# Expert stage of a token tower: bias product in one float32r matmul over 96 rows, layer norm by batch-norm statistics and ScalarE, new order of four engines

## The chip, the cores and the metric

One core of one Trainium2 chip runs the kernel. The metric is the device time of one execution in microseconds (us); lower is better. Before the change three executions took 694.46, 696.66 and 697.06 us, median 696.66. The profiled execution took 696.69 us.

## What is computed

The input is 128 sequences of 128 token ids. A first part turns ids into rows of 64 values (a gather, a small projection, a mean over equal earlier tokens). Attention with 4 heads of 64 is added to them. The last part, the one that changes, is a mixture of 8 experts over a layer norm, on each of 128 x 128 rows. Cut down, with the constants left out:

```python
def _layernorm(x): return (x - mean(x)) / sqrt(var(x) + 1e-5)

def _L0_ffn_ref(x, gamma, beta, Wr, br, W1, b1, W2, b2):
    xn = (x - mu) * rsqrt(var + 1e-5) * gamma + beta        # a second norm, of the normalised rows
    logits = xn @ Wr + br                                   # 8 experts
    w = softmax(top_k(logits, 2))                           # two of them get a weight, the other six 0
    y = sum over e of w[e] * (gelu(xn @ W1[e] + b1[e]) @ W2[e] + b2[e])
h = h + _L0_ffn_ref(_layernorm(h), ...)                     # 64 -> 128 -> 64, all experts computed
```

So the output of the experts splits into a weighted sum of second-layer products and the bias product w @ b2.

## The kernel before, in words

Work goes in 32 groups (NG) of 4 sequences (GB). Token position is the partition, so `resid[T, B, C]` holds all rows in SBUF from the first part to the end, and a group is a slice of 4 x 64 columns of it. Each engine runs its own list of instructions, written out by hand, and semaphores tie them together (`sweeps`, line 261): 35 attention steps, then expert steps up to step 36; the last five attention steps carry the first five expert steps (-2 to 2) behind them. Steps 4 to 29 of either kind are a hardware loop with two steps in its body. Inside `expert_step(k)` the names `k`, `k-1`, `k-2`, `k-3`, `k-4` are the groups that a step works on, in different phases. Most tiles exist twice (`ring`).

One group goes through the expert stage like this:

- Layer norm. POOL adds the attention's output bias to `resid` (L373). VectorE sums the rows (`hsum`, L1009) and scales the sum to `nmean` (L1014). POOL centres (`xc`, L379) and squares (`sq`, L386); VectorE sums the squares (`vsum`, L1019) and makes `var` (L1027); POOL raises it to -0.5 (`rstd`, L394); VectorE multiplies (`xn`, L1036, and a fifth copy of the first sequence, L1038). The factor (1 + eps)/64 and eps squared in L1027 fold the two norms that follow each other into one.
- TensorE transposes `xn` in 4 pieces (`turn_x`, L539). ScalarE applies gamma and beta on the way out, once in float32 (`xT`, L761) and once rounded to float32r (`xhi`, L766). VectorE takes the difference `xlo` (`x_low`, L1044).
- Logits are a float32 matmul (L551). Thirteen small VectorE operations (`route_...`, L933 to L986) find the two best experts; ScalarE's tanh (L821) and five small POOL operations (L398 to L419) make the weights `wfull` (128 x 32).
- `first_layer` (L652) is 12 float32r matmuls per pair of calls, in three terms (hi x hi, lo x hi, hi x lo) on two halves of the array; ScalarE applies Gelu (L816), 8 times 128x512. `second_layer` (L663) is a float32 product, 16 matmuls per sequence, which the trace shows as 32 records.
- `turn_weights` (L671) transposes `wfull` into 32 rows, ScalarE copies them (`wT`, L826), and `weigh_biases` (L676) multiplies them with `b2_diag`, a 32 x 256 block diagonal of b2, in float32; the trace shows two records. VectorE adds `resid` (`add_base`, L1049), multiplies second-layer output by weights (`mix`, L993) and sums over experts with that base as ninth column (`mix_sum`, L1003). SyncE stores each group.

PSUM is full: the transposes of `xn`, the transposed weights and the bias product share the bank `psM1`, so `turn_x` waits for `add_base` of two groups before, and `turn_weights` waits for `xhi`.

At the start ScalarE's queue issues the loads of all weights (L712 to L734), the last of them the four small blocks of `b2_diag`; VectorE splits w1 into its two float32r parts in attention step 1 (L1074, L1076) once all have landed.

## Time and profile before

| | |
|---|---|
| median of 3 executions | 696.66 us (694.46 to 697.06) |
| profiled execution, device time | 696.69 us |
| its span from first to last instruction | 694.9 us |
| TensorE matmul busy | 646.1 us, 93% |
| TensorE weight load busy | 493.1 us, 71% |
| VectorE busy | 600.3 us, 86% |
| ScalarE busy | 490.6 us, 71% |
| POOL (GpSimd) busy | 288.2 us, 41% |
| chain of waits that ended last, by engine | PE 73%, ACT 14%, issue 7%, DVE 2% |

The busy time of an engine is the time in which the profiler saw at least one of its instructions run. Two instructions that follow each other on one engine overlap in part, so what an instruction costs its engine is the distance from its start to the start of the next one, which is less than its own length. The timeline view gives both: the start, the length (for merged instructions the length of the run, with xN behind), and in brackets the idle time before it and who ended it. The last 1.8 us of the device time lie outside the span.

### The profile page before, as it was taken

The numbers are of one execution on the slowest core, as the hardware profiler recorded it, in microseconds if no ns is written. First come the engines' busy times: TensorE is split into PE (matmuls) and PEld (weight loads), VectorE is DVE, ScalarE is ACT, GpSimd is POOL, SyncE is SP. The second block draws the span as 40 slices with busy tenths as digits, with TensorE's granted clock in tenths as the row PEclk, the third lists the DMA queues.
The fourth block names the chain that finished last, engine by engine and source line by source line (L and its number), as shares of the span: only waits on it lengthen the run. The fifth ranks groups of instructions, "written<-read, shape, count | busy, mean of one in ns | idle before, by whom it ended". The sixth has DMA issues, their size and how long they took to land.

```text
span 694.9 us, 28258 instructions
## 1 busy us (share of the span) xinstructions
PE 646.1 (93%) x9473; PEld 493.1 (71%) x9473; DVE 600.3 (86%) x1983; ACT 490.6 (71%) x1187; POOL 288.2 (41%) x571
## 2 busy tenths in 40 slices
PE   4599999999999999999998699999999999999996
PEld 3367676767767667676766477778877788777885
DVE  4578888888888888888885479999999999999997
ACT  0177888787788878788887567667776666776672
POOL 2436344343433434343355434444444444444410
PEclk9999999999999999999999689999999999999999
DMA  5211111111111111111100000000000000000001
GB/s 128 79 39 45 38 44 37 48 44 38 42 38 47 39 43 44 38 44 36 28 2 1 1 2 18 15 15 15 15 15 15 15 8 15 15 15 15 17 18 25
DMA packets 45410, 20.77 MB, mean 30 GB/s; under 512 B 40610, under 2 KB 41250, under 8 KB 45378
## 3 DMA queue, kind: packets, MB, share of 16 engines
q1 hardware_dynamic: 40626, 19.12, 11.2%
q10 hardware_dynamic: 4704, 1.10, 0.8%
q8 instruction: 19, 0.31, 0.2%
q0 software_dynamic: 48, 0.13, 0.2%
q14 instruction: 13, 0.11, 0.1%
HBM read 16.05 MB, written 4.29 MB: 29 GB/s over the span
## 4 chain that ended last, share of the span: by engine, by line
PE 73%; ACT 14%; issue 7%; DVE 2%; POOL 1%; DMA 1%; ACTq 0%; DVEq 0%; POOLq 0%
PE psO L663 17%; PE psS L505 9%; ACT prob L744 9%; PE psT L514 8%; PE psS L652 8%; PE psT L652 6%; PE psM L595 5%; PE psM L605 5%; PE psO L527 3%; ACT probT L752 3%; PE psM L676 3%; PE psM L539 3%; PE psM L551 2%; PE psM L565 2%; ACT xt L772 2%
## 5 line engine op out<-in xcount | busy, mean ns | idle before, releaser
L744 ACT ACTIVATE prob<-psS,nmax 128x128 f32<-128x128 f32 x512 | 139.8, 392 | 1.4 <-DVE nmax L912 1.4
L663 PEld LDWEIGHTS psO<-w_sb,hT 128*64 128x64 f32 x4096 | 124.8, 138 | 16.6 <-issue 11.2
L663 PE MATMUL psO<-w_sb,hT 128*64 128x64 f32 x4096 | 133.7, 224 | 0.8 <-DVE prod L993 0.8
L816 ACT ACTIVATE hT<-psS,b_sb 128x512 f32<-128x512 f32 x128 | 81.0, 687 | 65.8 <-PE psS L652 65.6
L912 DVE TENSOR_REDUCE nmax<-psS 128x4 f32<-128x512 f32 x128 | 85.0, 686 | 37.5 <-PE psS L505 37.3
L752 ACT COPY probT<-psT 128x512 f32<-128x512 f32 x128 | 79.7, 623 | 45.6 <-PE psT L514 45.6
L1003 DVE TENSOR_REDUCE yout<-prod 128x64 f32<-128x576 f32 x128 | 95.5, 747 | 0.1
L514 PE MATMUL psT<-ident,prob 128*128 128x128 f32 x512 | 84.3, 287 | 9.0 <-ACT prob L744 8.8
L993 DVE TENSOR_TENSOR prod<-psO,wfull 128x512 f32<-128x512 f32 x128 | 87.8, 687 | 2.5 <-PE psO L663 2.3
L527 PE MATMUL psO<-u,probT 128*64 128x65 f32 x2048 | 81.8, 227 | 3.9 <-DVE onorm L922 1.9
L527 PEld LDWEIGHTS psO<-u,probT 128*64 128x64 f32 x2048 | 68.4, 138 | 18.1 <-issue 8.0
L514 PEld LDWEIGHTS psT<-ident,prob 128*128 128x128 f32 x512 | 54.0, 141 | 37.7 <-issue 20.9
L816 ACT ACTIVATE hT<-psT,b_sb 128x512 f32<-128x512 f32 x128 | 80.4, 681 | 0.0
L505 PE MATMUL psS<-z,xt 64*128 64x256 f32 x512 | 70.2, 393 | 0.0
L352 POOL TENSOR_TENSOR heads<-onorm 128x256 f32<-128x256 f32 x64 | 46.6, 728 | 55.2 <-DVE onorm L922 44.5
L428 POOL TENSOR_TENSOR var<-moments,eps_ln 128x4 f32<-128x4 f32 x32 | 6.6, 205 | 142.8 <-DVE moments L1112 142.8
L505 PEld LDWEIGHTS psS<-z,xt 64*128 64x128 f32 x512 | 47.5, 189 | 23.0 <-issue 18.9
L904 DVE SCALAR_TENSOR_TENSOR rel<-ids,key,causal 128x128 bf16<-128x128 int32 x128 | 50.8, 400 | 4.3 <-DVE halves L1102 4.1
L1120 DVE TENSOR_SCALAR xn<-resid,moments,rstd 128x64 f32 (+1 forms) x160 | 50.5, 380 | 2.0 <-POOL rstd L431 2.0
L394 POOL TENSOR_TENSOR rstd<-var,minus_half 128x4 f32<-128x4 f32 x32 | 32.6, 1019 | 46.2 <-DVE var L1027 42.4
L922 DVE TENSOR_TENSOR onorm<-psO,rden 128x512 f32<-128x512 f32 x64 | 44.3, 692 | 4.7
L595 PE MATMUL psM<-xt,m_w 64*128 64x512 f32 x128 | 37.1, 656 | 10.3 <-ACT xt L772 8.2
(141 smaller groups left out, 1209.5 us busy)
## 6 DMA issues: line engine op xcount, KB each, us to landing
ids<-x_ids SPq DMA_DIRECT2D x32, 256.0 KB, 3.3
pe_rows<-table SPq DMA_DIRECT2D x128, 48.0 KB, 1.7
out<-yout SPq DMA_DIRECT2D x32, 128.0 KB, 2.0
qkv<-w_qkv ACTq DMA_DIRECT2D x2, 192.0 KB, 4.5
w_f<-w ACTq DMA_DIRECT2D x2, 128.0 KB
w_sb<-w ACTq DMA_DIRECT2D x1, 256.0 KB
table<-emb_tab SPq DMA_DIRECT2D x1, 96.0 KB, 4.7
x_int<-x_ids SPq DMA_DIRECT2D x1, 64.0 KB, 1.8
```

The lines of the kernel that those rows point to most:

```text
L505: last = pe.matmul(S[r][:, 2 * q * T:2 * (q + 1) * T], xt[par][half:half + C, tok:tok + T], z[par][half:half + C, own:other + 1:other - ow ...
L514: last = pe.transpose(PT[q][:, h * T:h * T + T], prob[q][:, h, :], ident[:])
L527: last = pe.matmul(O[q][t:t + 64, h * (C + 1):(h + 1) * (C + 1)], probT[q][:, h, t:t + 64], u[par][:, b, h, :], start=True, stop=True)
L595: last = pe.matmul(M[1 - p][:], m_w[half:half + C, p * 2 * C:(p + 1) * 2 * C], xt[r][half:half + C, :], start=True, stop=True)
L652: done = pe.matmul(banks[d][:], w[half:half + C, p, :], x[r][half:half + C, :], start=first, stop=last)
L663: last = pe.matmul(Y[b % 2][t:t + 64].rearrange("p (c e) -> p e c", e=E)[:, e, :], hT[r][:, e, tok + t:tok + t + 64], w2_sb[:, e, :], star ...
L744: last = act.activation(prob[q][:, 2 * p + r, :], S[r][:, (2 * q + p) * T:(2 * q + p + 1) * T], ACT.Exp, bias=nmax[r][:, q, p:p + 1])
L752: act.copy(probT[q][:], PT[q][:].rearrange("p (h i) -> p h i", h=HEADS)).then_inc(s_pt, 1)
L816: act.activation(hT[r][:, e, :], L[e % 4][:], ACT.Gelu, bias=b1_sb[:, e:e + 1]).then_inc(b_gelu, 1)
L912: dve.tensor_reduce(nmax[r][:], S[r][:].rearrange("p (q h j) -> p q h j", q=2, h=2), AX.X, ALU.max, negate=True).then_inc(s_nmax, 1)
L993: dve.tensor_tensor(prod[r][:, b, :, 0:E], Y[q][:].rearrange("p (c e) -> p c e", e=E), wfull[r][:, b, :].unsqueeze(1).broadcast_to([T, C, ...
L1003: dve.tensor_reduce(yout[r][:, b, :], prod[r][:, b], AX.X, ALU.add).then_inc(b_final, 1)
```

## The change

The bias product becomes float32r. `wfull` is written three times side by side (128 x 96), so its transpose has 96 rows: rows 0 to 31 and 64 to 95 keep the rounded weight, rows 32 to 63 are turned into the weight's remainder by a new VectorE subtraction (`weights_low`). `b2_part` holds b2 rounded in rows 0 to 63 and its remainder in rows 64 to 95, so one matmul over 96 rows gives hi x hi + lo x hi + hi x lo. `b2_diag` needs 12 small loads in place of 4.

The layer norm takes the form that the attention part uses: VectorE's `bn_stats` (4) and `bn_aggr` (4) per group give mean and variance, POOL adds epsilon and raises to -0.5, VectorE makes `shift` = -mean x rstd, and ScalarE writes `xn` in five Identity activations with scale and bias. Gone are `hsum`, `nmean`, `xc`, `sq`, `vsum`, `ln_variance` and `ln_normalise`. (The epsilon is now added once, to the variance.)

All four compute engines get a new order in `expert_step`: on TensorE `weigh_biases` moves from the end of a step to behind the next step's first two `first_layer` calls; ScalarE's list is turned round, with the five activations between the last Gelu of one group and the first of the next; `x_low` and the first half of the routing move on VectorE from the step of the logits to the following one; POOL does epsilon and power in the same step as the statistics.

```diff
         w2_sb = sb("w2_sb", [H, E, C])
-        b2_diag = sb("b2_diag", [GB * E, GB * C])
+        b2_diag = sb("b2_diag", [3 * GB * E, GB * C])
+        b2_part = sb("b2_part", [3 * GB * E, GB * C], F32R)
...
         hmul = ring("hmul", [T, GB, E])
-        wfull = ring("wfull", [T, GB, E])
-        wT = ring("wT", [GB * E, T])
+        wfull = ring("wfull", [T, 3, GB, E])
+        wT = ring("wT", [3 * GB * E, T], F32R)
...
         HALVES = (0, 64)
-        FFN_LOADED = 16 * (11 + GB)
+        FFN_LOADED = 16 * (11 + 3 * GB)
...
                 pool.tensor_tensor(dst, dst, b_out_bc[:].unsqueeze(1).broadcast_to([T, GB, C]), ALU.add).then_inc(b_biased, 1)
-            def centre(g, r):
...
-            def squares(g, r):
...
+            def add_epsilon(g, r):
+                if at(g, 0):
+                    pool.wait_ge(s_xn, NG)
+                pool.wait_ge(b_moments, g + 1)
+                ge(pool, b_rstd, g - 1)
+                pool.tensor_tensor(var[r][:], moments[r][:, :, 1], eps_ln[:], ALU.add).then_inc(b_var, 1)
...
                 pool.wait_ge(b_hmul, g + 1)
-                pool.tensor_tensor(wfull[r][:], hmul[r][:], hot2[r][:], ALU.add).then_inc(b_w, 1)
+                pool.tensor_tensor(wfull[r][:], hmul[r][:].unsqueeze(1).broadcast_to([T, 3, GB, E]),
+                                   hot2[r][:].unsqueeze(1).broadcast_to([T, 3, GB, E]), ALU.add).then_inc(b_w, 1)
...
             def expert_step(k, par):
                 opp = 1 - par
-                if live(k - 1):
-                    inverse_deviation(k - 1, opp)
-                if live(k):
-                    centre(k, par)
-                    squares(k, par)
+                if live(k):
+                    add_epsilon(k, par)
+                    inverse_deviation(k, par)
                 if live(k - 2):
...
                     hot_difference(k - 2, par)
+                    spread_weight(k - 2, par)
                 if live(k + 2):
...
                 if live(k - 2):
-                    spread_weight(k - 2, par)
...
                     pe.wait_ge(s_w1, 2)
+                    pe.wait_ge(s_b2_part, 2)
...
                 ge(pe, b_xhi, g + 2 if live(g + 1) else 0)
-                pe.transpose(Wb[0:GB * E, 256:256 + T], wfull[r][:], ident[:]).then_inc(bpe_wT, 1)
+                pe.transpose(Wb[0:3 * GB * E, 256:256 + T], wfull[r][:], ident[:]).then_inc(bpe_wT, 1)
             def weigh_biases(g, r):
-                pe.wait_ge(b_wT, g + 1)
-                pe.matmul(Wb[:, 0:GB * C], wT[r][:], b2_diag[:], start=True, stop=True).then_inc(bpe_yb, 1)
+                pe.wait_ge(b_wlow, g + 1)
+                pe.matmul(Wb[:, 0:GB * C], wT[r][:], b2_part[:], start=True, stop=True).then_inc(bpe_yb, 1)
...
                 if live(k - 3):
+                    weigh_biases(k - 3, opp)
...
                 if live(k - 1):
...
                 if live(k - 3):
...
                     second_layer(k - 3, 3, opp)
-                if live(k - 2):
-                    weigh_biases(k - 2, par)
...
             act.wait_ge(s_b2z, 1)
-            for b in range(GB):
-                act.dma_start(b2_diag[b * E:b * E + E, b * C:b * C + C], b2).then_inc(s_ld_ffn, 16)
+            for part in range(3):
+                for b in range(GB):
+                    row = (part * GB + b) * E
+                    act.dma_start(b2_diag[row:row + E, b * C:b * C + C], b2).then_inc(s_ld_ffn, 16)
...
                 act.copy(probT[q][:], PT[q][:].rearrange("p (h i) -> p h i", h=HEADS)).then_inc(s_pt, 1)
+            def normalise_rows(g, r):
+                act.wait_ge(b_shift, g + 1)
+                ge(act, bpe_d, g - 1)
+                for slot in range(GB + 1):
+                    b = slot % GB
+                    last = act.activation(xn[r][:, slot, :], resid[:, bass.ds(g * GB + b, 1), :].rearrange("p o c -> p (o c)"),
+                                          ACT.Identity, scale=rstd[r][:, b:b + 1], bias=shift[r][:, b:b + 1])
+                last.then_inc(b_xn, 1)
...
             def take_weights(g, r):
...
                 ge(act, bpe_yb, g - 1)
-                act.copy(wT[r][:], Wb[0:GB * E, 256:256 + T]).then_inc(b_wT, 1)
+                act.copy(wT[r][:], Wb[0:3 * GB * E, 256:256 + T]).then_inc(b_wT, 1)
             def expert_step(k, par):
                 opp = 1 - par
+                if live(k - 3):
+                    activate(k - 3, 5, opp)
+                    take_weights(k - 3, opp)
+                    activate(k - 3, 6, opp)
+                    activate(k - 3, 7, opp)
+                if live(k - 1):
+                    normalise_rows(k - 1, opp)
                 if live(k - 2):
...
                     activate(k - 2, 2, par)
+                    squash_gap(k - 2, par)
                     activate(k - 2, 3, par)
-                    squash_gap(k - 2, par)
                 if live(k - 1):
...
                 if live(k - 2):
                     activate(k - 2, 4, par)
-                    activate(k - 2, 5, par)
-                    take_weights(k - 2, par)
-                    activate(k - 2, 6, par)
-                    activate(k - 2, 7, par)
...
                 dve.tensor_tensor(prod[r][:, b, :, 0:E], Y[q][:].rearrange("p (c e) -> p c e", e=E),
-                                  wfull[r][:, b, :].unsqueeze(1).broadcast_to([T, C, E]), ALU.mult).then_inc(b_prod, 1)
+                                  wfull[r][:, 0, b, :].unsqueeze(1).broadcast_to([T, C, E]), ALU.mult).then_inc(b_prod, 1)
...
                 dve.tensor_reduce(yout[r][:, b, :], prod[r][:, b], AX.X, ALU.add).then_inc(b_final, 1)
-            def ln_sum(k, par):
...
-            def ln_mean(k, par):
...
-            def ln_square_sum(k, par):
...
-            def ln_variance(k, par):
...
+            def ln_ready(g):
+                dve.wait_ge(b_biased, g + 1)
+            def ln_halves(g, r):
+                for b in range(GB):
+                    last = dve.bn_stats(halves[r][:, b, :], resid[:, bass.ds(g * GB + b, 1), :].rearrange("p o c -> p (o c)"))
+                last.then_inc(b_halves, 1)
+            def ln_halves_done(g):
+                if at(g, 0):
                     dve.wait_ge(s_rstd, NG)
-                ge(dve, b_rstd, k - 1)
-                dve.wait_ge(b_vsum, k + 1)
-                dve.tensor_scalar(var[par][:], vsum[par][:], (1.0 + EPS_LN) / C, EPS_LN ** 2, ALU.mult, ALU.add) \
-                   .then_inc(b_var, 1)
-            def ln_normalise(k, par):
...
+                dve.wait_ge(b_halves, g + 1)
+                ge(dve, b_shift, g - 1)
+            def ln_moments(g, r):
+                for b in range(GB):
+                    last = dve.bn_aggr(moments[r][:, b, :], halves[r][:, b, :])
+                last.then_inc(b_moments, 1)
+            def ln_shift(g, r):
+                if at(g, 0):
                     dve.wait_ge(pe_d, NG)
-                dve.wait_ge(b_rstd, k + 1)
-                ge(dve, bpe_d, k - 1)
-                dve.tensor_tensor(xn[par][:, 0:GB, :], xc[par][:], rstd[par][:].unsqueeze(2).broadcast_to([T, GB, C]),
-                                  ALU.mult)
-                dve.tensor_scalar(xn[par][:, GB, :], xc[par][:, 0, :], rstd[par][:, 0:1], None, ALU.mult).then_inc(b_xn, 1)
+                ge(dve, b_xn, g - 1)
+                dve.wait_ge(b_rstd, g + 1)
+                dve.scalar_tensor_tensor(shift[r][:], moments[r][:, :, 0], -1.0, rstd[r][:], ALU.mult, ALU.mult) \
+                   .then_inc(b_shift, 1)
...
                 dve.tensor_tensor(xlo[r][:], xT[r][:], xhi[r][:].bitcast(F32), ALU.subtract).then_inc(b_xs, 1)
+            def weights_low(g, r):
+                mid = slice(GB * E, 2 * GB * E)
+                dve.wait_ge(b_wT, g + 1)
+                dve.tensor_tensor(wT[r][mid], Wb[mid, 256:256 + T], wT[r][mid].bitcast(F32), ALU.subtract).then_inc(b_wlow, 1)
...
                 dve.tensor_tensor(w1_lo[:], w1_f[:], w1_hi[:].bitcast(F32), ALU.subtract).then_inc(s_w1, 1)
+                low = slice(2 * GB * E, 3 * GB * E)
+                dve.tensor_copy(b2_part[:], b2_diag[:]).then_inc(s_b2_part, 1)
+                dve.wait_ge(s_b2_part, 1)
+                dve.tensor_tensor(b2_part[low], b2_diag[low], b2_part[low].bitcast(F32), ALU.subtract).then_inc(s_b2_part, 1)
...
             def expert_step(k, par):
                 opp = 1 - par
+                if live(k - 4):
+                    mix_sum(k - 4, 0, par)
+                    mix_sum(k - 4, 1, par)
+                if live(k):
+                    ln_ready(k)
+                if live(k - 2):
+                    route_logits(k - 2, par)
+                if live(k):
+                    ln_halves(k, par)
+                if live(k - 2):
+                    route_top(k - 2, par)
+                    x_low(k - 2, par)
+                    route_equal(k - 2, par)
+                if live(k - 4):
+                    mix(k - 4, 2, par)
+                if live(k - 2):
+                    route_rank(k - 2, par)
+                if live(k - 3):
+                    weights_low(k - 3, opp)
+                if live(k):
+                    ln_halves_done(k)
+                if live(k - 2):
+                    route_best(k - 2, par)
+                if live(k):
+                    ln_moments(k, par)
+                if live(k - 2):
+                    route_hot(k - 2, par)
+                if live(k - 4):
+                    mix(k - 4, 3, par)
                 if live(k - 2):
                     route_rest(k - 2, par)
                 if live(k - 4):
                     mix_sum(k - 4, 2, par)
                 if live(k - 2):
                     route_top2(k - 2, par)
-                if live(k - 1):
-                    ln_normalise(k - 1, opp)
-                if live(k - 2):
-                    route_equal2(k - 2, par)
                 if live(k - 3):
                     add_base(k - 3, opp)
                 if live(k - 2):
+                    route_equal2(k - 2, par)
+                if live(k - 4):
+                    mix_sum(k - 4, 3, par)
+                if live(k - 2):
                     route_rank2(k - 2, par)
+                if live(k):
+                    ln_shift(k, par)
+                if live(k - 2):
+                    route_best2(k - 2, par)
                 if live(k - 3):
                     mix(k - 3, 0, opp)
                 if live(k - 2):
-                    route_best2(k - 2, par)
-                if live(k - 4):
-                    mix_sum(k - 4, 3, par)
-                if live(k - 2):
                     route_hot2(k - 2, par)
                 if live(k - 3):
-                    mix_sum(k - 3, 0, opp)
-                if live(k + 1):
-                    ln_sum(k + 1, opp)
-                if live(k):
-                    ln_square_sum(k, par)
-                if live(k - 3):
                     mix(k - 3, 1, opp)
-                if live(k - 1):
-                    route_logits(k - 1, opp)
-                    x_low(k - 1, opp)
-                    route_top(k - 1, opp)
-                if live(k):
-                    ln_variance(k, par)
-                if live(k - 1):
-                    route_equal(k - 1, opp)
-                if live(k - 3):
-                    mix_sum(k - 3, 1, opp)
-                if live(k - 1):
-                    route_rank(k - 1, opp)
-                if live(k - 3):
-                    mix(k - 3, 2, opp)
-                if live(k - 1):
-                    route_best(k - 1, opp)
-                if live(k + 1):
-                    ln_mean(k + 1, opp)
-                if live(k - 1):
-                    route_hot(k - 1, opp)
-                if live(k - 3):
-                    mix(k - 3, 3, opp)
             def handover():
                 pass
```

## Rows read from the trace of the kernel before

**Rows 1.** Busy time of each engine (x records), granted clock, 420 to 550 us

```profile
420.00:550.00 130.00, 130.00 (x2344) 103.85 (x2340) 129.11 (x417) 90.67 (x171) 57.80 (x128) 1.00 0.06 14
```

**Rows 2.** Timeline of PE: start us, length us, instruction; step starts, and one step's rows

```profile
413.06 0.50 PE L652 MATMUL psS<-xhi,w_hi 64*128 64x512 f32 x2
...
508.26 0.50 PE L652 MATMUL psS<-xhi,w_hi 64*128 64x512 f32 x2
...
509.85 0.62 PE L551 MATMUL psM<-wr_diag,xT 128*128 128x16 f32 x4
510.34 0.28 PE L671 MATMUL psM<-ident,wfull 128*32 128x128 f32 x1
...
512.57 0.69 PE L676 MATMUL psM<-b_diag,wT 32*128 32x256 f32 x2
513.20 0.50 PE L652 MATMUL psS<-xhi,w_hi 64*128 64x512 f32 x2
...
676.94 0.50 PE L652 MATMUL psS<-xhi,w_hi 64*128 64x512 f32 x2
```

**Rows 3.** Timeline of DVE, the operations that go and their neighbours

```profile
505.89 0.42 DVE L1036 TENSOR_TENSOR xn<-xc,rstd 128x256 f32<-128x256 f32 x1
506.23 0.25 DVE L1038 TENSOR_SCALAR xn<-xc,rstd 128x64 f32<-128x64 f32 x1
...
509.23 0.41 DVE L1009 TENSOR_REDUCE hsum<-resid 128x4 f32 x1
...
509.88 0.68 DVE L993 TENSOR_TENSOR prod<-psO,wfull 128x512 f32<-128x512 f32 x1
...
511.38 0.16 DVE L1027 TENSOR_SCALAR var<-vsum 128x4 f32<-128x4 f32 x1
511.57 0.19 DVE L944 TENSOR_TENSOR eq<-lg,top 128x32 f32<-128x32 f32 x1
```

**Rows 4.** Timeline of DVE in the attention stage: its batch-norm operations

```profile
204.67 0.60 DVE L1102 BATCH_NORM_STATS2 halves<-resid 128x6 f32 x4
...
205.69 0.37 DVE L1112 BATCH_NORM_AGGREGATE moments<-halves 128x2 f32<-128x6 f32 x4
```

**Rows 5.** Timeline of ACT, one expert step, behind eight exponentials of attention

```profile
201.68 2.18 ACT L744 ACTIVATE prob<-psS,nmax 128x128 f32<-128x128 f32 x8
...
508.37 0.78 ACT L761 ACTIVATE xT<-psM,beta,gamma 128x512 f32<-128x512 f32 x1 [0.69 <-PE psM L539]
509.05 0.77 ACT L766 ACTIVATE xhi<-psM,beta,gamma 128x512 fp32r<-128x512 f32 x1
509.71 1.26 ACT L816 ACTIVATE hT<-psS,b_sb 128x512 f32<-128x512 f32 x2
510.85 0.24 ACT L826 COPY wT<-psM 32x128 f32<-32x128 f32 x1
...
514.21 1.26 ACT L816 ACTIVATE hT<-psS,b_sb 128x512 f32<-128x512 f32 x2 [1.97 <-PE psS L652]
```

**Rows 6.** Timeline of POOL, last of the weights' five operations, same step

```profile
510.04 0.25 POOL L419 TENSOR_TENSOR wfull<-hmul,hot 128x32 f32<-128x32 f32 x1 [0.17 <-POOL hmul L412]
```

**Rows 7.** Timeline at the handover: POOL's last residual add and power, PE behind it

```profile
393.08 0.45 POOL L360 TENSOR_TENSOR resid<-resid,attn 128x128 f32<-128x128 f32 x1
393.49 1.02 POOL L394 TENSOR_TENSOR rstd<-var,minus_half 128x4 f32<-128x4 f32 x1
...
395.95 1.11 PE L539 MATMUL psM<-ident,xn 128*128 128x128 f32 x4 [3.06 <-DVE xn L1038]
```

**Rows 8.** Timeline of ACT and its queue at the start of the kernel

```profile
17.12 1.73 ACTq L734 DMA_DIRECT2D b_diag<-b  x4
25.93 0.59 ACT L772 COPY xt<-psM 128x512 f32<-128x512 f32 x1 [18.61 <-PE psM L584]
```

**Rows 9.** Timeline of DVE in attention step 1, where expert weights are split

```profile
29.79 0.39 DVE L1074 CAST w_hi<-w_f 128x512 fp32r<-128x512 f32 x1
...
31.81 1.21 DVE L1120 TENSOR_SCALAR xn<-resid,moments,rstd 128x64 f32<-128x64 f32 x5 [0.64 <-POOL rstd L431]
```

More of the change, by code:

```diff
@@ L140, in build_program @@
         rcnt = ring("rcnt", [T, GB])
-        hsum = ring("hsum", [T, GB])
-        nmean = ring("nmean", [T, GB])
-        xc = ring("xc", [T, GB, C])
-        sq = ring("sq", [T, GB, C])
-        vsum = ring("vsum", [T, GB])
+        shift = ring("shift", [T, GB])
         var = ring("var", [T, GB])
@@ L218, in build_program @@
             sem(f"a_{n}") for n in ("pe_dots", "nmax", "exp", "pe_t", "pt", "pe_v", "rden", "on", "attn", "h1"))
-        (b_hsum, b_nmean, b_xc, b_sq, b_vsum, b_var, b_rstd, b_xn, bpe_d, b_xT, b_xhi, b_xs) = (
-            sem(f"b_{n}") for n in ("hsum", "nmean", "xc", "sq", "vsum", "var", "rstd", "xn", "pe_d", "xT", "xhi", "xs"))
+        (b_halves, b_moments, b_var, b_rstd, b_shift, b_xn, bpe_d, b_xT, b_xhi, b_xs) = (
+            sem(f"b_{n}") for n in ("halves", "moments", "var", "rstd", "shift", "xn", "pe_d", "xT", "xhi", "xs"))
         (bpe_lg, b_lg, b_top, b_eq, b_rank, b_best, b_hot1, b_rest, b_top2, b_eq2, b_rank2, b_best2, b_hot2,
@@ L230, in build_program @@
         s_heads2 = sem("a_heads2")
-        b_whalf = sem("b_whalf")
+        b_whalf, b_wlow, s_b2_part = sem("b_whalf"), sem("b_wlow"), sem("b2_part")
         s_store = [sem("store_a"), sem("store_b")]
```

18 lines of the change are left out of this document (removed).

## The prediction

> **What bounds the kernel now.** I read the page first, then the busy time by stretch, then the timelines of the single engines over one expert step. In the expert stage PE is busy all of the time, at full clock, and DVE for 129.11 of 130 us; ACT is busy for 90.67 and POOL for 57.80 [rows 1]. So two engines run at their limit and two have room. A step begins with a first layer: from the one at 413.06 to the one at 676.94 us, 29 steps on, (676.94 - 413.06)/29 = 9.10 us [rows 2]. PE shows no gap in it, so PE sets the 9.10. DVE's own need is 9.10 x 129.11/130 = 9.04. Both must shrink if a step is to shrink: that is the question here.
>
> **PE, per step.** The bias product is two float32 records and holds PE from 512.57 to 513.20, 0.63 us [rows 2]. It becomes one float32r record of 256 columns. The nearest row for that type is the first layer: 12 matmuls of 512 columns, two at a time on half the array, from 508.26 to 509.85, so 0.265 a pair [rows 2]. Half the columns would be 0.13, the lower bound; one record of today's product costs 0.31, the upper. I take 0.24, nearer the upper, since a matmul that stands alone between other kinds hides nothing of its turnaround. The weights' transpose loads 96 columns in place of 32 and streams the same 128; bounds 0 and 0.10, taken 0.03. PE: 9.10 - 0.63 + 0.24 + 0.03 = 8.74 (8.60 to 8.88). Of its place: it now waits for `weights_low`, with the second layer queued behind it, but the transpose that it hangs on lies 2.0 us of second layer (to 512.57) and 1.59 us of first layer ahead [rows 2].
>
> **DVE, per step.** Costs are distances between starts. Removed: `hsum` and, behind it, `vsum`, 509.88 - 509.23 = 0.65; `var` 511.57 - 511.38 = 0.19, and its twin `nmean` (same form) 0.19; `xn` 0.34, and its fifth piece 0.25 less the 0.09 by which neighbours overlap, 0.16. Sum 1.53 [rows 3]. Added: four statistics 0.60 - 0.09 = 0.51 and four aggregates 0.37 - 0.09 = 0.28 [rows 4]; `shift`, one 128x4 operation, 0.10 (0.07 to 0.19). `weights_low` reads PSUM over 128 columns; between the 128x512 multiplication (0.68) and a 128x32 one (0.19) [rows 3] its length is 0.29. If it overlaps its neighbours it costs 0.20, if on neither side, with a semaphore's wait, 0.42; I take 0.33, the middle. DVE: 9.04 - 1.53 + 0.89 + 0.33 = 8.73 (8.60 to 8.91).
>
> One form of instruction is new in this stage. In this trace all steady expert operations of DVE start at partition 0 and overlap by some 0.09 [rows 3]; `weights_low` starts at partition 32, and no row shows such a one. The Trainium skill, VectorE: DVE Perf Modes, section "Two Vector instructions with no wait between them", says that an instruction whose operands start in another group of 32 partitions than those of the one before is held until all earlier ones are finished. By that both this operation and the next lose their overlap and the upper bound above holds; the sum for DVE would be 8.82.
>
> **ACT, per step.** ACT needs 9.10 x 90.67/130 = 6.35 [rows 1], and its free time lies in two waits, of 1.97 and 0.69 us [rows 5]. It gets five Identity activations of 128x64 with scale and bias. An exponential of 128x128 with bias alone costs 2.18/8 = 0.27, a Gelu of 128x512 (510.85 - 509.71)/2 = 0.57, Identity of 128x512 with both operands 509.71 - 509.05 = 0.66 [rows 5]. So 64 columns with both: 0.27, less 64 x (0.57 - 0.27)/384 = 0.05, plus 0.09, is 0.31; bounds 0.20 and 0.66. Five are 1.5; ACT needs 7.9 of some 8.8. They fall into the 1.97 gap between two groups' Gelus [rows 5]; if they run over it, the 0.69 wait ahead of `xT` takes the rest. On the path: 0. No table load: `xT` is Identity already and stands beside Gelu.
>
> **POOL, per step.** `xc` and `sq` go, a 128x4 addition comes; `wfull` writes 96 columns for 32, between 0 and 0.50 more than its 0.25, taken 0.15. It ends at 510.29 and the transpose starts at 510.34 [rows 2, 6]: just in time, so the extra could be felt. But `hot2`, from which the weights follow, no longer has a sum of the old group between itself and the first `mix`, and `hmul` no longer stands behind the output bias. Cost 0, and up to 0.3 a step if that gains nothing. POOL's power (1.02 [rows 7]) now has to lie between `moments` and `shift`, where DVE has one multiplication of 0.6 and three long operations more; behind `shift` would queue the next `mix`.
>
> **Step.** PE 8.74 and DVE 8.73 are level. Before, PE's 9.10 stood 0.06 above DVE's need with no wait; two equal lists that trade data five times a step will lose a little, 0.03. Forecast 8.77, saving 0.33; 29 steps: -9.6 us.
>
> **Handover.** PE stood idle for 3.06 us for the transpose of group 1, behind DVE's `xn`, behind a power that POOL ran only after its last residual adds, 393.49 [rows 7]. Now that power is one step earlier on POOL, ahead of those adds. What is late next: `x_low` of group 0, which moves behind the last attention sums on DVE, with the logits' addition and a maximum (0.1 each), the statistics 0.51 and its own 128x512 (about the 0.6 of a multiplication of that size, [rows 3]) ahead of the first layer: 1.4 us. 3.06 - 1.4 = 1.6 or so; taken -1.5, bounds -3 (TensorE's clock, down at the handover, comes back sooner) and +1 (the five activations for group 0 queue behind attention's exponentials).
>
> **Start.** Eight more loads on ACT's queue cost 8 x 0.43 = 3.5 us; the four end at 18.85, so the twelve at 22.3, and ACT's first work is at 25.93 [rows 8]. The split of w1 that needs all loads is at 29.79 [rows 9]. Splitting b2 there adds a copy and a 32-row subtraction, some 0.5 us, ahead of a wait of 0.64 for POOL [rows 9]: 0. If the loads landed over 7 us later than they are issued, attention step 1 would slip. The larger memset and SyncE's list: 0. The tail does the same eight mixes and sums after the last first layer: 0.
>
> **Sum.** -9.6 - 1.5 = -11.1. The profiled execution took 696.69 (span 694.9, 1.8 outside it), the median 696.66, so the two stand level: **685.6 us**.
>
> **Rivals.**
> - *DVE alone sets the step, `weights_low` held on both sides.* For: DVE is within 1% of its limit, and no row shows that form. Against: nothing in rows. with its upper bound DVE needs 8.82, and 8.85 a step: -7.3 - 1.5 = 687.9. Chance 0.16. By the Trainium skill's rule above this is what would come.
> - *The product is no cheaper as one record over 96 rows* (0.6 us, alone or with a wait on `weights_low` ahead of it). For: a new wait with second layer queued behind it. Against: the slack of some 3 us. PE 9.13: +0.9 - 1.5 = 696.1. Chance 0.08. This is also the case in which the change does not do what it says.
> - *ACT becomes the bound, slower.* Place: the five activations, ahead of the next group's first Gelu. It decides from (9.10 - 6.35)/5 = 0.55 each. At 0.60 ACT needs 9.35: 29 x 0.25 - 1.5 = +5.8, 702.5. For: two operands are only seen at 128x512 (0.66). Against: width is most of that 0.66. Chance 0.08.
> - *The handover gives more*, 5 us with clock, and the product costs 0.15: 29 x 0.42 + 5 = -17, 679.5. Chance 0.06.
> - The forecast's own case: 0.62.
>
> **Numbers.** Own range, from the bounds: a step between 8.65 and 8.92 gives -13.0 to -5.2, the handover -3 to +1: 680.6 to 692.5. The better-handover case adds little on the low side, the two cases at 696 and above hold 0.16 and are left out: range 681 to 692.5. What a measurement can tell from no change is 0.5%, 3.5 us. Faster 0.84, within it 0.08, slower 0.08.
>
> **What would show it.** In the changed profile: one record for the product, under 0.31 to the next start; 29 steps of 8.77; PE still without a gap and DVE over 98% busy, else my balance is wrong; `weights_low` 0.29 long, with its distance to the next start telling the first rival; the five activations 0.30 apart, and the first Gelu's wait near 0.4; the first `xn` transpose of group 1 before 395 us. A PE gap ahead of the product, of `turn_weights` or of the second layer makes the prediction wrong, as does a step over 8.95.

## The result, and the profile after

The changed kernel takes 691.79 us in the median of 6 executions (689.98 to 692.9), the kernel before 696.62 (693.62 to 697.2): ratio 0.9939, 95% interval 0.9914 to 0.9964, 4.8 us faster. The forecast was 685.6. The profiled execution took 692.68 us with a span of 690.8, against 696.69 and 694.9.

Busy time by stretch in the changed kernel, the row that answers to [rows 1]:

```profile
420.00:550.00 130.00, 129.45 (x2366) 105.35 (x2363) 128.47 (x478) 117.65 (x248) 45.85 (x114) 1.00 0.06 14
```

ACT took on 1.8 us a step (117.65 for 90.67), POOL lost some, and PE is no longer busy all the time, while DVE, given less work, is as busy as before. Now PE's timeline, answering to [rows 2]: the first step after the handover, two steps in the middle, the last full step.

```profile
412.09 0.50 PE L644 MATMUL psS<-xhi,w_hi 64*128 64x512 f32 x2
...
508.19 0.62 PE L543 MATMUL psM<-wr_diag,xT 128*128 128x16 f32 x4
508.72 0.31 PE L663 MATMUL psM<-ident,wfull 128*96 128x128 f32 x1
508.96 2.08 PE L655 MATMUL psO<-w_sb,hT 128*64 128x64 f32 x64
510.98 0.50 PE L644 MATMUL psS<-xhi,w_hi 64*128 64x512 f32 x2
...
512.58 0.38 PE L668 MATMUL psM<-b_part,wT 96*128 96x256 f32 x1
512.89 2.08 PE L655 MATMUL psO<-w_sb,hT 128*64 128x64 f32 x64
...
517.10 0.62 PE L543 MATMUL psM<-wr_diag,xT 128*128 128x16 f32 x4
517.82 0.31 PE L663 MATMUL psM<-ident,wfull 128*96 128x128 f32 x1
518.06 2.08 PE L655 MATMUL psO<-w_sb,hT 128*64 128x64 f32 x64
520.07 0.50 PE L644 MATMUL psS<-xhi,w_hi 64*128 64x512 f32 x2
...
526.18 0.62 PE L543 MATMUL psM<-wr_diag,xT 128*128 128x16 f32 x4
...
672.46 0.50 PE L644 MATMUL psS<-xhi,w_hi 64*128 64x512 f32 x2
```

A step now takes (672.46 - 412.09)/29 = 8.98 us, not 8.77. From start to start the steps alternate: most looped ones take 8.85 to 8.9 or 9.05 to 9.15 in turn; the three behind the loop take 8.81 to 8.83, which is TensorE's own need. The product is one record, 0.31 long by the distance to the next (512.58 to 512.89). Look at the distance from the logits (L543) to the weights' transpose (L663): 0.53 at 508 and 0.72 at 517, where four short matmuls need 0.47. The missing 0.25 is a wait of the transpose. At 508.72, too, it starts 0.06 behind the end of the weights (508.66).

DVE in the changed kernel over the same time, from one second-best expert (`hot`, L992) to the next, and on to the next logits' addition:

```profile
506.79 0.18 DVE L992 TENSOR_TENSOR hot<-rank,best 128x32 f32<-128x32 f32 x1
...
508.90 0.19 DVE L939 TENSOR_TENSOR lg<-psM,br_bc 128x32 f32<-128x32 f32 x1
509.05 0.63 DVE L1017 BATCH_NORM_STATS2 halves<-resid 128x6 f32 x4
...
511.06 0.18 DVE L955 TENSOR_TENSOR rank<-eq,descend 128x32 f32<-128x32 f32 x1
511.27 0.28 DVE L1051 TENSOR_TENSOR wT<-psM,wT 32x128 fp32r<-32x128 f32 x1
511.58 0.19 DVE L959 TENSOR_REDUCE best<-rank 128x4 f32<-128x32 f32 x1
511.69 0.37 DVE L1029 BATCH_NORM_AGGREGATE moments<-halves 128x2 f32<-128x6 f32 x4
511.98 0.16 DVE L964 TENSOR_TENSOR hot<-rank,best 128x32 f32<-128x32 f32 x1
512.16 0.69 DVE L999 TENSOR_TENSOR prod<-psO,wfull 128x512 f32<-128x512 f32 x1
...
515.89 0.18 DVE L992 TENSOR_TENSOR hot<-rank,best 128x32 f32<-128x32 f32 x1
...
517.91 0.18 DVE L939 TENSOR_TENSOR lg<-psM,br_bc 128x32 f32<-128x32 f32 x1
```

And POOL from that second-best expert to the weights:

```profile
516.15 0.26 POOL L399 TENSOR_TENSOR hdif<-hot 128x32 f32<-128x32 f32 x1 [0.92 <-DVE hot L992]
516.49 0.24 POOL L404 TENSOR_TENSOR hmul<-hdif,wfirst 128x32 f32<-128x32 f32 x1
516.68 0.73 POOL L370 TENSOR_TENSOR resid<-resid,b_out_bc 128x256 f32 x1
517.37 0.39 POOL L411 TENSOR_TENSOR wfull<-hmul,hot 128x96 f32<-128x96 f32 x1
```

`weights_low` (L1051) starts 0.21 after `rank`, and the maximum behind it 0.31 later, as its own length has ended: no overlap on either side. Then follow the chain. The weights are ready at 517.76 and the transpose starts at 517.82: it waited for POOL, and POOL for `hot`, 1.93 us before. `hot` to the logits' addition is 2.02 us in DVE's order. The two are nearly equal, so PE waits at the transpose for what follows from `hot`, and DVE waits at `lg` for the logits, which stand just ahead of that transpose on PE: in one step the first wait shows, in the next the second. The waits close a circle over two steps: logits at 508.19, `lg` 508.90, `hot` 515.89, transpose 517.82, next logits but one 526.18. That is 17.99 us for two steps, 9.00 each. A sum of either engine's work doesn't show it. So far this is a reading of one trace; the experiments test it.

In the kernel before, the same way on DVE and POOL:

```profile
508.46 0.18 DVE L986 TENSOR_TENSOR hot<-rank,best 128x32 f32<-128x32 f32 x1
508.94 0.73 POOL L373 TENSOR_TENSOR resid<-resid,b_out_bc 128x256 f32 x1
```

From this `hot` to the transpose at 510.34 [rows 2] it was 1.88 us, and the output bias lay on the way already.

At the handover (PE of the changed kernel, answering to [rows 7]) one wait has been exchanged for two. Attention's last products are the row of L518:

```profile
385.52 1.08 PE L530 MATMUL psM<-ident,xn 128*128 128x128 f32 x4 [1.58 <-ACT xn L753]
...
389.77 2.00 PE L518 MATMUL psO<-u,probT 128*64 128x65 f32 x32
394.33 0.50 PE L644 MATMUL psS<-xhi,w_hi 64*128 64x512 f32 x2 [2.55 <-DVE xlo L1045]
...
396.17 1.11 PE L530 MATMUL psM<-ident,xn 128*128 128x128 f32 x4
...
401.82 0.50 PE L644 MATMUL psS<-xhi,w_hi 64*128 64x512 f32 x2 [1.46 <-ACT hT L819]
```

The kernel before has them here:

```profile
388.61 2.00 PE L527 MATMUL psO<-u,probT 128*64 128x65 f32 x32 [1.95 <-DVE onorm L922]
```

Where the 4.1 us between the two spans come from: the step at 412.09 starts 0.97 earlier than the one at 413.06, the 29 steps give 263.88 - 260.37 = 3.51, and behind them 0.38 is given back. The 0.97 is one profile against one: in two profiles of one and the same kernel (both edits, below) that step starts at 409.88 and at 411.18.

### The profile page after: what moved, and what is told of

Its sections match the earlier page's. It is cut to its first block, busy times and chain, and to the rows that moved or that the text cites. A ratio compares the mean times of both kernels' runs of the same rounds, so it can differ in the third digit from the quotient of the medians.

```text
span 690.8 us, 28492 instructions
## 1 busy us (share of the span) xinstructions
PE 639.0 (92%) x9441; PEld 492.2 (71%) x9441; DVE 594.9 (86%) x2113; ACT 545.4 (79%) x1347; POOL 261.6 (38%) x539
## 4 chain that ended last, share of the span: by engine, by line
PE 54%; issue 17%; ACT 15%; DVE 8%; POOL 4%; DMA 1%; DVEq 1%; ACTq 0%; POOLq 0%
PE psS L496 9%; ACT prob L737 9%; PE psO L655 8%; PE psT L505 8%; PE psM L587 5%; PE psM L597 5%; PE psS L644 4%; PE psO L518 3%; PE psT L644 3%; ACT probT L745 3%; PE psM L557 2%; ACT xt L775 2%; PE psM L530 1%; PE psM L543 1%; DVE prod L1056 1%
## 5 line engine op out<-in xcount | busy, mean ns | idle before, releaser
L1009 DVE TENSOR_REDUCE yout<-prod 128x64 f32<-128x576 f32 x128 | 92.4, 743 | 0.0
L999 DVE TENSOR_TENSOR prod<-psO,wfull 128x512 f32<-128x512 f32 x128 | 87.7, 687 | 2.4 <-PE psO L655 1.3
L819 ACT ACTIVATE hT<-psT,b_sb 128x512 f32<-128x512 f32 x128 | 84.2, 686 | 0.0
L518 PE MATMUL psO<-u,probT 128*64 128x65 f32 x2048 | 81.6, 227 | 2.3 <-DVE onorm L928 0.4
L518 PEld LDWEIGHTS psO<-u,probT 128*64 128x64 f32 x2048 | 68.3, 138 | 16.3 <-issue 6.5
L421 POOL TENSOR_TENSOR var<-moments,eps_ln 128x4 f32<-128x4 f32 x32 | 6.6, 206 | 142.4 <-DVE moments L1123 142.4
L753 ACT ACTIVATE xn<-resid,shift,rstd 128x64 f32 (+1 forms) x160 | 56.6, 442 | 0.0
L378 POOL TENSOR_TENSOR var<-moments,eps_ln 128x4 f32<-128x4 f32 x32 | 6.5, 204 | 106.0 <-DVE moments L1029 102.4
```

Of the source, the lines that this page charges most:

```text
L518: last = pe.matmul(O[q][t:t + 64, h * (C + 1):(h + 1) * (C + 1)], probT[q][:, h, t:t + 64], u[par][:, b, h, :], start=True, stop=True)
L753: last = act.activation(xn[r][:, slot, :], resid[:, bass.ds(g * GB + b, 1), :].rearrange("p o c -> p (o c)"), ACT.Identity, scale=rstd[r][ ...
L819: act.activation(hT[r][:, e, :], L[e % 4][:], ACT.Gelu, bias=b1_sb[:, e:e + 1]).then_inc(b_gelu, 1)
L999: dve.tensor_tensor(prod[r][:, b, :, 0:E], Y[q][:].rearrange("p (c e) -> p c e", e=E), wfull[r][:, 0, b, :].unsqueeze(1).broadcast_to([T, ...
L1009: dve.tensor_reduce(yout[r][:, b, :], prod[r][:, b], AX.X, ALU.add).then_inc(b_final, 1)
```

## The experiments

Steps are means over the same 29, read from PE's timeline of each kernel. A time with a star is a single execution and has no ratio, since executions of the kernel before alone differ by up to 4.6 us (692.97 to 697.57 on one chip). Ratios are to the kernel before on the same chip.

| kernel | us a step | median us | ratio (95%) |
|---|---|---|---|
| before | 9.10 | 696.62 | |
| changed | 8.98 | 691.79 | 0.9939 (0.9914 to 0.9964) |
| low rows first | 8.84 | 687.28 | 0.9884 (0.9855 to 0.9913) |
| remainder left out | 8.89 | 689.77* | |
| output bias last | 8.84 | 688.89* | |
| DVE's loop written out | 8.90 | 689.16* | |
| low rows and bias | 8.82 | 685.71 | 0.9876 (0.9857 to 0.9896) |
| the same again | 8.82 | 686.96 | 0.9885 (0.9858 to 0.9912) |
| norm and orders alone | 9.10 | 696.17 | 1.0005 (0.9983 to 1.0027) |
| product alone | 9.50 | 709.03 | 1.0207 (1.0189 to 1.0225) |
| product alone, low rows | 9.14 | 697.88* | |
| half the columns | 8.75 | 685.76* | |
| one more POOL operation | 9.09 | 693.42* | |
| low, bias, x_low first | 8.82 | 683.46 | 0.9841 (0.9812 to 0.9871) |

**The remainder at partition 0.** The middle third of the rows and the first change places; `b2_part` stays, since both hold the rounded b2.

```diff
-                mid = slice(GB * E, 2 * GB * E)
+                mid = slice(0, GB * E)
```

> The changed kernel with the weights' remainder in rows 0 to 31 instead of 32 to 63, so that no VectorE operation of the expert stage starts at another partition than 0; the product adds the same three terms. Theory A (VectorE is now the bound, and its subtraction at partition 32 is held back and holds back the next): the way from the rank operation's start to the maximum's behind the subtraction falls from 0.52 to some 0.32 us, and both kinds of step get shorter, mean from 8.98 to about 8.87, -3 us. Theory B (the loop's turn of VectorE costs it 0.25 us once in two steps, the rest is TensorE's own 8.81): the slow steps of 9.13 fall by the 0.2 to about 8.95, the fast ones of 8.86 stay: mean 8.9, -2.5 us. Rival C (partition 32 costs nothing, the 0.3 around it is a semaphore's way): nothing changes, 8.98.

All steps now take 8.81 to 8.87. DVE, with the same operations at partition 0:

```profile
509.62 0.18 DVE L955 TENSOR_TENSOR rank<-eq,descend 128x32 f32<-128x32 f32 x1
509.72 0.27 DVE L1051 TENSOR_TENSOR wT<-psM,wT 32x128 fp32r<-32x128 f32 x1
509.94 0.19 DVE L959 TENSOR_REDUCE best<-rank 128x4 f32<-128x32 f32 x1
...
510.33 0.16 DVE L964 TENSOR_TENSOR hot<-rank,best 128x32 f32<-128x32 f32 x1
510.41 0.69 DVE L999 TENSOR_TENSOR prod<-psO,wfull 128x512 f32<-128x512 f32 x1
```

`rank` to the maximum is 0.32 for 0.52: 0.20 is what starting at another partition cost there. Rival C falls. A mean of 8.84 is a little below what A and B gave. By the Trainium skill (VectorE: DVE Perf Modes, "Two Vector instructions with no wait between them") an instruction is held that starts in another group of 32 partitions than the last one that used the same memory; the trace agrees, with 0.1 lost on either side. A third 0.1 lies further on: the multiplication at L999, the next operation that reads PSUM, and at partition 0, starts 0.18 after `hot` in the changed kernel (511.98 to 512.16), here 0.08 (510.33 to 510.41), and 0.08 too where the subtraction is left out (next). So the partition cost 0.3 a step, which is how far the way from `lg` to `hot` falls, 6.99 to 6.67.

**The remainder left out.** The product then runs on rounded weights.

```diff
-                    weights_low(k - 3, opp)
...
-                pe.wait_ge(b_wlow, g + 1)
+                pe.wait_ge(b_wT, g + 1)
```

> The changed kernel without VectorE's subtraction of the rounded weights (the remainder term is left out; the middle rows keep the rounded weight), so VectorE has 0.42 us less to do per step. Theory A: VectorE's need falls from 8.87 to 8.45, TensorE's own 8.81 becomes the step: 29 x 0.17 = -4.9 us. Theory B: the same 8.81 to 8.83 in every step, no alternation left. Rival C (the wait of the weights' transpose for POOL is what costs): the steps keep alternating and the mean stays above 8.93.

A and B both fail: with less work the steps are longer (8.82 and 8.97 in turn) than with the operation at partition 0. C has the alternation right and the mean too high. The trace shows why the relief was small: the maximum waits for `rank`'s result anyway, 0.43 and 0.32 us, a gap that the subtraction had filled. So VectorE's sum of work doesn't set the step.

**The output bias last.** In POOL's `expert_step`:

```diff
+                if live(k - 2):
+                    all_weights(k - 2, par)
                 if live(k + 2):
                     add_output_bias(k + 2)
-                if live(k - 2):
-                    all_weights(k - 2, par)
```

> The changed kernel with POOL's output bias (0.73 us) behind the sum of the weights instead of ahead of it, so the weights are ready 0.7 us earlier. Theory A (VectorE bound): TensorE's wait of 0.2 to 0.3 at the weights' transpose goes, and comes back at another place, mean 8.95, no change beyond 1 us. Theory B (loop turn): VectorE waits in the step after the turn for the logits and is late only from there; with the transpose earlier TensorE runs at 8.82, so -4 us. Rival C (POOL's chain is the cost): -4 us too, and the fast steps don't change.

8.84, and no alternation. A falls. B's reason for it was wrong in that DVE's loop isn't what makes the circle (next). What is left, 8.85 in nearly every step where PE needs 8.81, is DVE's own need: `hot` to `lg` is 2.01 to 2.02 in every step, so `lg` never waits, and the transpose starts 1.44 behind `hot`.

**DVE's loop written out.**

```diff
-            looped(eng, expert_step, LOOP_B)
+            if eng in (nc.vector,):
+                steps(expert_step, *LOOP_B)
+            else:
+                looped(eng, expert_step, LOOP_B)
```

> The changed kernel with VectorE's 26 looped expert steps written out, the other engines still looped. Theory A (VectorE's work is the bound): no change, mean 8.95 to 8.98. Theory B (VectorE pays the turn of the hardware loop once in two steps): the slow steps of 9.13 become 8.85, mean 8.85, -3.5 us. Rival C (the turn on POOL or ScalarE costs): the alternation stays.

8.96 and 8.81 in turn, but for two steps of 9.10 and 9.20; 8.90 in the mean. Without the loop the way from `lg` to `hot` takes 6.77 in either step, for 6.99 and 6.84 in turn; the alternation stays. B explains a half of what it should and isn't the cause.

From these four I formed theory L, the circle described above. It gives numbers for what had been seen, with the way from `lg` to `hot` that each trace shows: with the low rows `lg` to `hot` falls from 6.99 (508.90 to 515.89) to 6.67, and 17.99 - 0.32 = 17.67 is 8.84 a step (measured 8.84); without the remainder it is 6.79, so 17.79, 8.90 (measured 8.89); with DVE's loop written out 6.77, so 17.77, 8.89 (measured 8.90). The next two kernels were forecast by it.

**Both edits,** the low rows first and the output bias last, as in the diffs above.

> Both edits at once: the remainder in rows 0 to 31 and POOL's output bias behind the sum of the weights. Theory L (two needs level, 8.81 on TensorE and 8.86 on VectorE, plus a tie through POOL: from the second best expert to the weights' transpose it is as long as from there to the logits' addition, so whichever is late, one of the two waits): with VectorE's need at 8.66 and the tie cut, every step is TensorE's 8.81 or 8.82, mean 8.82, -0.5 us against either edit alone. Theory A (VectorE's need alone): 8.82 as well, but then the bias edit adds nothing to the low rows' 8.84. A rival in which another 0.1 of VectorE's time is left in the path gives 8.84 to 8.86.

Every step takes 8.80 to 8.83 in both profiles of this kernel: TensorE's own need, as L says, and A too.

**One more POOL operation,** a 128x32 addition whose result nobody reads, ahead of `wfull`, in the changed kernel:

```diff
+                pool.tensor_tensor(spare[r][:], hmul[r][:], hot2[r][:], ALU.add)
```

> The changed kernel with one more POOL addition of 128x32 (its result is not used) ahead of the sum of the weights, d = 0.2 to 0.25 us more on the way from the second best expert to the weights' transpose. Theory L (a circle of waits over two steps: logits' end, VectorE's logits addition to the second best expert, POOL, the weights' transpose, TensorE's next logits; it measures 9.01 + 8.90 = 17.91 us against two steps of 8.81): the circle grows by d, so the mean step by d/2: 8.98 to 9.08 or 9.10, +3 to +3.5 us. Theory A (VectorE's need is the bound): 8.98 stays until POOL itself is late. Rival (each step's transpose is late by d): +d a step, 9.2, +6 to +7 us.

POOL's timeline of this kernel, around the added operation:

```profile
515.53 0.73 POOL L371 TENSOR_TENSOR resid<-resid,b_out_bc 128x256 f32 x1
516.22 0.25 POOL L412 TENSOR_TENSOR spare<-hmul,hot 128x32 f32<-128x32 f32 x1
516.43 0.38 POOL L413 TENSOR_TENSOR wfull<-hmul,hot 128x96 f32<-128x96 f32 x1
```

The operation puts off `wfull` by d = 0.21 (516.43 - 516.22). The mean step grows from 8.98 to 9.09, by 0.11, half of d; two looped steps together grow from 17.99 to 18.21, by d. Nothing on DVE got slower by it: `lg` to `hot` stays 6.99. So it is a circle over two steps, not a wait in each, and not DVE's need.

**The norm and the orders alone,** with the old float32 product on 32 rows in the new place (the loads of b2 are single again too):

```diff
-        wfull = ring("wfull", [T, 3, GB, E])
-        wT = ring("wT", [3 * GB * E, T], F32R)
+        wfull = ring("wfull", [T, GB, E])
+        wT = ring("wT", [GB * E, T])
...
-                pe.matmul(Wb[:, 0:GB * C], wT[r][:], b2_part[:], start=True, stop=True).then_inc(bpe_yb, 1)
+                pe.matmul(Wb[:, 0:GB * C], wT[r][:], b2_diag[:], start=True, stop=True).then_inc(bpe_yb, 1)
...
-                    weights_low(k - 3, opp)
```

> The changed kernel with the old bias product (float32, 32 rows, two records, no remainder), so only the layer norm and the orders are new. TensorE needs 8.81 + 0.31 = 9.12, VectorE 8.45 to 8.55. All theories: TensorE is the bound at 9.10 to 9.12, no alternation, and all that is left is the handover's 1 us: 695 to 696. If it comes below 9.0 a step, the product's second record cost less than I read.

9.10 a step and no change of the time. The first part of the change gains nothing by itself, because PE, with its two records for the product, is the bound.

**The product alone,** in the kernel before with its old order; `weights_low` stands in DVE's step ahead of `route_rank`:

```diff
+        b2_part = sb("b2_part", [3 * GB * E, GB * C], F32R)
...
-        wT = ring("wT", [GB * E, T])
+        wT = ring("wT", [3 * GB * E, T], F32R)
...
+                if live(k - 2):
+                    weights_low(k - 2, par)
```

> The kernel before with the float32r product alone: the weights' remainder is subtracted on VectorE ahead of the rank operation, layer norm and orders stay. TensorE needs 8.79, VectorE 9.04 + 0.42 if the operation at partition 32 is held on both sides, 9.04 + 0.2 if not. Theory L and A: VectorE is the bound, a step takes 9.4 to 9.5 and the kernel is slower by 9 to 12 us, 706. Rival (partition 32 costs nothing): 9.25, +4 us. Rival (TensorE alone matters): 8.8, -9 us.

9.50 a step, 2% slower. DVE had 0.06 us to spare and got over 0.4 more. It is the bound: `hot` to `lg` takes 2.01 or 2.02 in every step, so `lg` never waits for the logits, and from one `lg` to the next it is 9.50 to 9.54. PE's steps alternate all the same (9.31 and 9.72). Neither part gains alone; the norm's relief of DVE makes room for the product's subtraction.

The same with the remainder at partition 0:

> The kernel before with the product alone, its remainder now in rows 0 to 31. If the operation at partition 32 cost its 0.2 by being held and holding, the 9.51 us a step of the product alone falls by 0.2, or by more where the circle of waits carries it: 9.2 to 9.3. If holding is not it, 9.5 stays.

It fell to 9.14, by 0.36, more than the 0.2 of the held pair and lower than forecast. The traces show the three places here too: 0.78 to 0.66 ahead of the subtraction, 0.31 to 0.20 behind it, 0.22 to 0.10 between `rank` and the multiplication that next reads PSUM, 0.35 together. `lg` never waits here either (2.01 to 2.02 behind `hot`), so this kernel is bound by DVE alone; the transpose's wait for `wfull` (0.37 at partition 32, about 0.2 now) is no circle.

**Half the columns** of the product (bias of the other half left out), on top of both edits:

```diff
-                pe.matmul(Wb[:, 0:GB * C], wT[r][:], b2_part[:], start=True, stop=True).then_inc(bpe_yb, 1)
+                pe.matmul(Wb[:, 0:GB * C // 2], wT[r][:], b2_part[:, 0:GB * C // 2], start=True, stop=True).then_inc(bpe_yb, 1)
```

> Both edits, and the product over 128 of its 256 columns only (the bias of the other half is left out), so that its time splits into columns and turnaround; now it takes 0.31 to 0.32 on TensorE. If a float32r matmul over the full array streams a column per clock as the first layer's pairs do, half the columns save 0.05: 0.26 and steps of 8.76. If it streams a column in two clocks, they save 0.11: 0.21 and steps of 8.70. If weights' loading sets the time, nothing: 0.31.

PE's timeline of this kernel at the product and the matmuls behind it:

```profile
510.01 0.33 PE L668 MATMUL psM<-b_part,wT 96*128 96x128 f32 x1
510.27 2.09 PE L655 MATMUL psO<-w_sb,hT 128*64 128x64 f32 x64
```

0.26 for 128 columns (510.01 to 510.27), 0.31 for 256 (508.45 to 508.76 with both edits), steps of 8.75: 128 columns cost 0.05, a column per clock at 2.4 GHz (the granted clock is full there). Drawn on to no columns, the two points leave 0.21 of turnaround, the time that this matmul takes whatever its columns.

**x_low first,** against both edits on the same chip:

```diff
                 if live(k - 2):
                     route_logits(k - 2, par)
+                if live(k - 2):
+                    x_low(k - 2, par)
+                    route_top(k - 2, par)
                 if live(k):
                     ln_halves(k, par)
                 if live(k - 2):
-                    route_top(k - 2, par)
-                    x_low(k - 2, par)
                     route_equal(k - 2, par)
```

> Low rows and late bias, and on VectorE the remainder of the activations (x_low) ahead of the top expert's maximum and the four statistics, so the first layer's last operand is ready 0.6 us earlier. Steady steps are TensorE's own 8.82 and stay. At the handover TensorE waits 2.55 us for it in group 0 and 1.45 us later; if both waits shrink by 0.6 the kernel gains 0.6 to 1.2 us. Rival (the second wait is for ScalarE's Gelus of the group before, not for this): 0.6 us at most. Rival (the routing, now later by the 0.6, makes the weights late): steps above 8.82, slower.

> Low rows and late bias once more, beside the version with x_low first: 8.82 a step. The time from run to run differs by up to 1.5 us, which I put down to when TensorE's clock comes back at the handover: where the step that starts at about 401 us takes 8.8 the run is the faster one, where it takes 10.3 the slower.

683.46 against 686.96, 3.5 us for an expected 0.6 to 1.2. The steps are unchanged. PE's timeline with its waits at the handover, x_low first (the kernel with both edits waits 2.55 and 1.45 there, as the changed one does, to 0.01):

```profile
392.38 0.51 PE L644 MATMUL psS<-xhi,w_hi 64*128 64x512 f32 x2 [1.89 <-DVE xlo L1045]
...
398.53 0.50 PE L644 MATMUL psS<-xhi,w_hi 64*128 64x512 f32 x2 [0.87 <-ACT hT L819]
...
407.84 0.50 PE L644 MATMUL psS<-xhi,w_hi 64*128 64x512 f32 x2
```

The waits shrink by 0.66 (2.55 to 1.89) and 0.58 (1.45 to 0.87), as forecast. In the profiles the first looped step starts 3.34 earlier (407.84 for 411.18): 0.42 of that lies ahead of the handover, 1.24 is these waits, less 0.53 in two new short ones for Gelus. The rest, some 2.2, is left for the clock. Busy time by stretch in both kernels, this one first (the column behind the engines is the granted clock):

```profile
395.00:400.00 5.00, 3.61 (x25) 2.12 (x23) 2.83 (x20) 5.00 (x12) 2.36 (x7) 1.00 0.00 0
400.00:410.00 10.00, 10.00 (x177) 7.83 (x177) 8.47 (x33) 10.00 (x23) 4.27 (x10) 1.00 0.01 3
```

```profile
395.00:400.00 5.00, 4.44 (x25) 2.67 (x23) 1.47 (x12) 4.98 (x11) 2.77 (x7) 0.75 0.01 2
400.00:410.00 10.00, 9.11 (x126) 7.19 (x128) 6.92 (x32) 8.32 (x18) 3.24 (x8) 0.83 0.01 2
```

The granted clock is full (2.4 GHz) from 395 us on in the first, behind a PE that was idle for shorter times; in the second it is 0.75 and 0.83 in the mean, part of each stretch at 1.2 GHz. In the single profiles the step ahead of the first looped one takes 8.8 us where the clock is back, or 10.3, for the same kernel too (both edits: 8.8 in one profile, 10.3 in the other); with x_low first 9.3, its waits included. Whether the edit always brings the full clock, one profile doesn't settle. On one chip the executions of the two don't overlap (683.01 to 684.62 against 685.58 to 687.72); four of both edits on another chip took 684.51 to 686.87. This version is 1.6% faster than the kernel before and faster than the changed one, 683.46 against 691.79.

## Why the prediction was wrong

The direction held, and both engines' needs fell as argued. But a step is not the greater of the two needs, and the size came out at less than half: 4.8 us for 11.1, a saving of 0.12 a step for 0.33, and 0.97 at the handover for 1.5. The time, 691.79, still lies in the stated range of 681 to 692.5, at its slow end. The prediction's own signs of being wrong came, a wait of PE at `turn_weights` and a step over 8.95.

- *The step that failed* is "Step", with POOL's "Cost 0" ahead of it: two needs level at 8.74 and 8.73, and 0.03 for the trade between them. The needs were 8.81 and 8.85, which would have made a step of 8.85. It was 8.98. The 0.13 more, 3.8 us over 29 steps, is the circle through POOL. Cutting the tie (bias last) gives 8.84 with all else as it was; making it longer by 0.21 gives half of that per step.
- *Why POOL was put at 0.* The prediction saw that `wfull` came just in time before [rows 2, 6], and took 0 because `hmul` no longer stands behind the output bias. But `wfull` stands behind that bias in either order. `hot` to the transpose was 1.88 before and is 1.93 now: `wfull` grew by 0.14 (0.25 to 0.39), and the new order gave back 0.09. The comparison that mattered was with `hot` to the logits' addition in the new order, 2.02 us. The "up to 0.3 a step" that it named as bound covers the 0.13.
- *`weights_low`*: 0.42 by the distances around it, the upper bound, for the 0.33 taken, and 0.1 more on the next multiplication that reads PSUM, which the prediction had no term for. The rival of the held operation was right in its mechanism and nearer in time than the forecast; with DVE at 8.85 it alone would have given 8.85 a step, and 687.9. Moving the remainder to partition 0 gave 0.14 a step, 4 us.
- *The product on PE*: 0.31, again the upper bound, for 0.24; 29 x 0.07 = 2.0 us of PE's need. The lower bound, 0.13 by the first layer's pairs, was 0.18 too low: it had no room for the turnaround of 0.21. The transpose grew by 0 to 0.02, for 0.03.
- *The other DVE terms* held one by one: statistics 0.51 (518.01 to 518.52 in the changed kernel), aggregates 0.29, `shift` 0.11. With the 0.2 more for `weights_low` DVE's sum would be 8.93, and its need was 8.85; which of the other terms, the removed ones or the new neighbours, saved the 0.1 wasn't taken apart.
- *Two slips in the sums*: DVE's lower bound comes to 8.57 from the terms as given, not 8.60; and the better-handover rival's saving of 0.42 a step forgets DVE, whose 8.73 allows 0.37. Neither changes the forecast.
- *ACT*: five activations take 1.66 (510.49 to 512.15) for 1.5, and the next Gelu follows them at once, where a wait of 0.4 was forecast; PE does not wait for it. The rival in which they bind did not come.
- *Handover*: the power did come in time (383.07 on POOL), and group 1's transposes no longer wait for anything, yet they start at 396.17, not before 395, behind a first layer that itself is late. What the +1 bound named did come: group 0's five activations queue behind attention's exponentials (1.58), attention's last products start at 389.77 for 388.61, and `x_low` then costs 2.55. The 0.97 that is left is less than what two profiles of one kernel differ by here (1.3), so the handover's size stays open.
- *Start and tail*: nothing at the start, as forecast (0.09 at 200 us); the tail gave back 0.38, for 0.
- *No gain from the product*: did not come, but it would have, and worse, without the new norm.

## What to carry to other kernels

When two engines are level, the sum of each one's work is only a lower bound of the step: follow every way from one engine through others back to itself, over more than one step, and compare the two ways that start at the same result. A step time that alternates can be the sign of such a circle (the product alone alternates on PE without one), and delaying one member by d tells over how many steps it runs, by the share of d that comes back in each. An operation whose result is needed late (here an output bias) belongs behind the ones that somebody waits for. And of the small matmul that stood alone here two thirds were turnaround (0.21 of 0.31).

## What was not expected of the hardware

- A VectorE operation at partition 32 between operations at partition 0 cost 0.3 us more than at partition 0: 0.1 ahead of it, 0.1 on the operation behind, and 0.1 on the next operation that read PSUM, with others between.
- Leaving an operation out can save nothing: a dependent VectorE operation started 0.32 to 0.43 us after its source where nothing stood between, and 0.32 with a subtraction at partition 0 between.
- The same kernel's TensorE clock comes back at different times after the idle stretch at 390 us, worth some 1.5 us of a run.
